# Loading the weights of experts 0 to 3 after the last slot state of a perceiver block

## The edit

The wait for the last state moves from ahead of expert 5 to ahead of expert 0. All eight experts' loads are then issued behind it, in the same order as before. The waits ahead of experts 4 and 7 stay. Tiles, sizes and all other engines' programs are unchanged.

```diff
             for e in range(E):
-                if e == LATE:
+                if e == 0:
+
+                    sp.wait_ge(h_ready, ITERS + 1)
+                elif e == LATE:
 
                     sp.wait_ge(aw_lo, 2 * C)
-                elif e == LATE + 1:
-
-                    sp.wait_ge(h_ready, ITERS + 1)
                 elif e == LATE + 3:
 
                     sp.wait_ge(k_proj, 2)
                 sp.dma_start(gu_of(e), d["gu"][e]).then_inc(in_ex[e], 16)
                 sp.dma_start(dn_of(e), d["dn"][e]).then_inc(in_ex[e], 16)
```

## The computation

```python
x = x + xattn(_layernorm(x), ctx_1024, ...)  # k, v of the context; 3 iterations:
    # q of the slots, softmax over the slots, updates = attn @ v, slots = gru_cell(updates, slots)
x = x + attn(_layernorm(x), ...)             # 16 heads of 64, scores + position term (cumulative
    # sigmoid gates pick rows of q @ pos_emb), softmax, @ v, @ Wout + b_out
x = x + ffn(_layernorm(x), ...)              # 8 experts, top 2 of them by the router:
    gate_up = jnp.einsum('nd,edh->enh', x_flat, gate_up_w)          # (8, 256, 1024)
    hidden = jax.nn.silu(gate_up[..., :512]) * gate_up[..., 512:]
    expert_out = jnp.einsum('enf,efd->end', hidden, down_w)         # (8, 512, 256)
```

## Baseline

| | |
|---|---|
| median of 3 runs | 124.3 us (124.15 to 124.47) |
| the profiled execution's own time | 124.6 us |
| its span on the slowest core | 122.9 us (all cores: 120.8 to 122.9) |
| TensorE busy | 111.1 us (90%) |
| VectorE, ScalarE, GpSimd busy | 73.0, 56.0, 20.7 us |
| granted TensorE clock | 1.000 on every core |
| moved by DMA | 21.25 MB, mean 173 GB/s |

### Its profile

The page is one execution under the profiler, slowest core; times in us unless marked ns, Lnnn a source line. Parts: engine busy times, 40 slices in busy tenths (PEclk is TensorE's granted clock), DMA queues, the critical chain, the costliest instruction groups (busy, mean ns, idle before and its releaser), DMA issues.

```text
span 122.9 us, 3251 instructions; the slowest of 8 cores (120.8 to 122.9 us)
## 1 busy us (share of the span) xinstructions
PE 111.1 (90%) x1303; PEld 70.4 (57%) x1303; DVE 73.0 (59%) x258; ACT 56.0 (46%) x178; POOL 20.7 (17%) x31
## 2 busy tenths in 40 slices
PE   5999878999998798979989999869799999999992
PEld 2547764689578565868623973335373435444481
DVE  5275698797779826397384259998533775222200
ACT  4002899997539943499610260542510123222220
POOL 4013147400021093300921000000001000000000
PEclk9999999999999999999999999999999999999999
DMA  1999999999999999300009999995000000000000
GB/s 27 180 275 276 317 384 336 275 311 349 323 316 324 343 347 299 132 0 5 0 0 328 243 287 285 335 344 240 0 0 0 5 0 0 0 0 5 3 3 21
DMA packets 4928, 21.25 MB, mean 173 GB/s; under 512 B 942, under 2 KB 1457, under 8 KB 3505
## 3 DMA queue, kind: packets, MB, share of 16 engines
q1 hardware_dynamic: 4767, 20.78, 53.4%
q10 hardware_dynamic: 146, 0.26, 0.7%
HBM read 20.97 MB, written 0.07 MB: 171 GB/s over the span
## 4 chain that ended last, share of the span: by engine, by line
PE 51%; issue 26%; DVE 17%; ACT 3%; POOL 1%; POOLq 0%; DVEq 0%
PE bank L987 11%; PE bank L649 7%; PE bank L1004 7%; PE bank L804 6%; PE bank L642 6%; PE bank L688 3%; PE bank L995 2%; PE bank L670 2%; DVE e L1131 2%; DVE mx L1137 2%; DVE arena L1266 1%; PE bank L770 1%; DVE e L1178 1%; PE bank L731 1%; PE bank L678 1%
## 5 line engine op out<-in xcount | busy, mean ns | idle before, releaser
L649 PE MATMUL bank<-idle 128*128 128x512 f16 x104 | 28.5, 411 | 3.4 <-DVE arena L1418 1.7
L649 PEld LDWEIGHTS bank<-idle 128*128 128x128 f16 x104 | 10.1, 107 | 15.6 <-issue 4.5
L482 ACT ACTIVATE e<-e,shift,rinv 128x64 f32<-128x64 f32 x31 | 13.2, 428 | 0.6 <-DVE shift L1144 0.6
L804 PE MATMUL bank<-arena,e 128*64 128x129 f32 x156 | 10.1, 276 | 2.5 <-DVE e L1178 2.2
L804 PEld LDWEIGHTS bank<-arena,e 128*64 128x64 f32 x156 | 8.6, 136 | 3.8 <-DVE e L1178 3.0
L357 POOL TENSOR_TENSOR aqk<-aqk 128x1024 f16<-128x1024 f32 x4 | 8.4, 2132 | 11.6 <-ACT aqk L474 5.9
L626 ACT ACTIVATE arena<-bank 128x256 f32<-128x256 f32 x8 | 3.1, 384 | 15.4 <-PE bank L987 15.4
L1493 DVE SCALAR_TENSOR_TENSOR arena<-arena,bank 128x256 f32<-128x256 f32 x8 | 3.4, 420 | 10.7 <-ACT arena L626 10.7
L642 PE MATMUL bank<-q,arena 128*128 128x64 f16 x234 | 8.0, 193 | 1.0 <-DVE arena L1266 0.9
L642 PEld LDWEIGHTS bank<-q,arena 128*128 128x128 f16 x234 | 7.3, 98 | 2.4 <-DVE arena L1266 2.0
L350 POOL TENSOR_TENSOR ln_r<-ln_var,minus_half 128x1 f32<-128x1 f32 x3 | 1.7, 554 | 35.2 <-DVE ln_var L1046 35.2
(11 more groups left out here) (202 smaller groups left out, 217.0 us busy)
## 6 DMA issues: line engine op xcount, KB each, us to landing
gu_early<-in_gu SPq DMA_DIRECT2D x4, 1024.0 KB, 23.3
aqk<-in_aqk SPq DMA_DIRECT2D x1, 2048.0 KB, 18.8
dn_early<-in_dn SPq DMA_DIRECT2D x4, 512.0 KB, 24.3
aqk<-in_gu SPq DMA_DIRECT2D x2, 1024.0 KB, 10.8
arena<-in_gu SPq DMA_DIRECT2D x2, 1024.0 KB, 13.2
arena<-in_ctx_main SPq DMA_DIRECT2D x3, 516.0 KB, 9.0
av<-in_av SPq DMA_DIRECT2D x1, 1024.0 KB, 21.7
wo<-in_wo SPq DMA_DIRECT2D x1, 1024.0 KB, 22.3
```

The source lines that it names most:

```text
L482: ins = act.activation(e32[:, t], e32[:, t], ACT.Exp, scale=rinv[:, t:t + 1], bias=shift[:, t:t + 1], accum_out=sm[:, t:t + 1])
L649: pe.matmul(bank[:, b, :], idle16[:, 0:P], idle16[:], start=True, stop=True)
L804: last = pe.matmul(U[c * N:(c + 1) * N], e32[:, t], X[:, t, c], start=(t == 0), stop=(t == MT - 1))
```

## Timing with the edit

New time over old: 0.9946, so faster.

The kernel after the change took 124.12 us (median of 21 runs), the kernel before 124.96 us on the same chips (median of 21 runs; the 124.3 us ahead of the prediction were three of them). The ratio is 0.9946 with a 95% interval of 0.9926 to 0.9965: faster by 0.54%, or 0.44 to 0.92 us. Runs in which a die was disturbed are left out of the ratio.

The account below looks back on a forecast made before the run. The prediction took TensorE to set the end, with expert weights arriving in time (term 0). From 124.3 us it took off 0.3 us for a gap and added 0.3 us for new traffic: 124.3 us, range 123.6 to 125.2.

Parts of the forecast that it names:

- faster by over 0.3%: Whole kernel: outcome of a time more than 0.3% shorter, given chance 0.25 (within 0.3% 0.45, slower 0.30).
- Expert 7 lands near 107 us, needed at 113.78, term on the path 0.: Expert weights: all eight, 12.6 MB at 295 GB/s, take 42.7 us from 64.5 us; the last arrives in time, costing 0.
- The way to slower: Expert weights: eight cores pull from one memory at 243 GB/s, expert 7 lands at 116.3 us, kernel 126.8 us; slower 0.30.
- Nothing early gets its data sooner.: Early loads: no gain there, since experts 0 to 3 stood last in the queue.
- If traffic caused the gap of 0.26 us, 0.3 us comes back.: Second state iteration: its gap hangs on no engine; moving 6.3 MB away from about 31 to 51 us may return 0.3 us.
- About 20 us of attention and first expert work now run under traffic, which can cost one or two such gaps, 0.3 to 0.5 us.: 86 to 107 us, formerly with idle DMA engines: traffic there can cost 0.3 to 0.5 us, entered as +0.3 us.

## Looking back

### Why the prediction was wrong

The prediction was 124.3 us, no change; measured were 124.12 us against 124.96 us, a ratio of 0.9946 (0.9926 to 0.9965), so it is faster by 0.54%, and the chance given to "faster by over 0.3%" was 0.25. That 124.3 lies so near 124.12 is luck: three runs had put the kernel before at 124.3 us, and 21 put it at 124.96.

The main cause of the gain: experts 0 to 3 no longer load during the second iteration, so TensorE's instruction refill there is not held up. The second iteration took 14.41 to 15.46 us by core before, 14.81 us on average, and 14.42 or 14.43 us on all eight after. Its 16 KB instruction packet started 5.4 to 7.6 us after the first state before and 2.6 to 3.1 us after it in the changed kernel. With the traffic as before but TensorE's instructions shifted by 144 places, so that the refills fall elsewhere, the iteration took 14.40 to 14.43 us on every core (kernel time 0.9968 of the kernel before, interval 0.9934 to 1.0001); with the traffic begun only after the first state it took up to 15.75 us again on cores at full clock; and with the traffic moved over the third iteration that one grew from 14.57 us to as much as 15.22 us. The kernel's time is that of the slowest core. In the two profiles that core lost 0.46 us in its second iteration before and nothing after; the spans differ by 0.7 us, and the rest of that is the first iteration's own scatter (first state at 33.76 us on that core before, 33.52 us after).

The Trainium skill, page "Runtime: NRT & Kernel Launch", section "Instruction fetch mechanics", says that an engine's instructions come in blocks of 16 KiB, 256 instructions, over a DMA queue of its own, and that the cost is mostly hidden. The trace agrees on the size (16,384 bytes, 241 to 259 instructions between two); hidden it was only where the packet started early enough.

Point by point:

- "Expert 7 lands near 107 us, needed at 113.78, term on the path 0." Right in substance. The traffic ended near 104 us and the last expert's matmuls began at 113.09 us with no wait for a transfer. The way to slower, a rate of 243 GB/s, did not come: only the first two slices of the long stretch were near that (249 and 219 GB/s), the other eleven moved 294 to 372 GB/s. That the eight cores draw on one memory, the reason given for it, is shown by no run here.
- "Nothing early gets its data sooner." It holds as far as the traces go: the first state stood at 32.18 to 33.76 us before and 32.14 to 33.52 us after, on average 32.63 and 32.58 us. With the experts held back only until the first state, the gain was gone (ratios 1.0104 and 1.0016).
- "If traffic caused the gap of 0.26 us, 0.3 us comes back." The mechanism was right, the size too small. The chain shows one core and only what TensorE stood still; that core's iteration was 0.46 us longer, and two other cores had lost 1.04 us each. Which core ends last changes from run to run, so the gaps of all eight count. The other cores' traces were there to be read.
- "About 20 us of attention and first expert work now run under traffic, which can cost one or two such gaps, 0.3 to 0.5 us." This is the step that failed most plainly: the term of +0.3 us measured nothing. It cancelled the gain in the sum. Without it the sum is 124.0 us, a gain of 0.24%; the rest of the measured 0.54% (0.67 us) would have to come from the term above, which had been sized at 0.3 us. From the last state to the final addition it takes 57.64 to 57.68 us on all eight cores before and after. What the traces speak for is not a price of traffic by the microsecond but one of a refill that is asked for one block ahead and comes late for a block that is used up fast. In the iterations TensorE goes through a block in about 6.4 us (on one core of the changed kernel the refills start 2.7 and 9.1 us after the first state), while the delay was 2.7 to 4.9 us and the packet had to start some 3 us before it was needed. In the stretch that the change puts under traffic, the refill about 65.4 us after the first state (at 98 us) is followed by the next only 79.7 us after it: 14 us for a block, so even a late one comes in time (on one core it started 69.3 us after the first state, and the time from the last state to the end was no longer there).

### What to carry to other kernels

Where a trace shows TensorE standing still with "issue" as releaser in a dense run of small matmuls, look for the 16 KB packets of the instruction queue beside it, and on all cores, not on the slowest alone. Large prefetches that aren't needed for long are best placed where TensorE uses its instructions slowly, long matmuls or waits on other engines; here 12.6 MB under the attention and the experts cost nothing and 6.3 MB under the iterations cost 0.5%. Shifting the instruction stream moves such a gap and tells it apart from a data hazard at the same line.

### What the runs showed of the hardware beyond that

- Under some 300 GB/s of weight traffic, a 16 KB instruction packet that starts 2.6 to 3.3 us after the first state without traffic started 5.4 to 8.8 us after it. The Trainium skill, page "DMA: Bandwidth & Descriptors", section "Queues, rings and completion order", says that each DMA engine takes its queues in turn, packet by packet; the 3 to 6 us measured here are what such a turn cost this packet, or what lay ahead of it in the engine, and no run here parts the two.
- The stall follows the end of that packet. In 14 of 15 gaps of 0.24 us or more in the same group of matmuls, over four traces, TensorE went on 1.3 to 1.6 us after the packet had ended, in the last one 0.9 us after it. Why it takes that long is not shown.
- Stalls of 1.69, 1.80 and 2.26 us were each followed by a granted clock of 0.50 for about 3 us, which roughly doubled their price: with the stall of 1.80 us iteration 2 was longer by 3.5 us (17.94 against 14.42). On the cores with stalls of 0.24 to 1.11 us the clock stayed at 1.00. Such a stall is not the only thing that goes before a fall: with the traffic over the third iteration, one core was granted 0.50 from 19.1 to 22.5 us, in the first block, and the cause was not followed.
- Traffic of some 300 GB/s slowed neither an iteration nor the part behind the last state by itself: iteration 2 took 14.40 to 14.43 us under it with the instructions shifted, and that part took 57.64 to 57.68 us with 6.3 MB or 12.6 MB arriving. For the first block, which loads in every run, there is no run without traffic.
